# Routing by half batches instead of whole batches, with x added on TensorE

### Which function is being tuned?

```python
aw = aw[:, :, 0] - lam * aw[:, :, 1]
attn = jnp.einsum('bhts,bhsd->bhtd', aw, v)
normed = x32 * jax.lax.rsqrt(jnp.mean(x32 * x32, axis=-1, keepdims=True) + 1e-05)
attn = normed * subln_w * (1.0 - LAMBDA_INIT)
...
x = x + ga * jnp.einsum('bte,fe->btf', out, Wo)
h = _layernorm(x, axis=-1) * (1 + cb) + sb
logits = jnp.einsum('btd,ed->bte', h, router_w)
top_vals, top_idx = jax.lax.top_k(logits, 2)
...
x = x + gb * moe(h)
```

### What was edited?

The loop runs over 8 halves instead of 4 batches. While half n gets x added, is scaled and routed, half n+1 is joined, clamped and normed between those steps, and the positions of half n-1 are worked out. x is put into the PSUM sum of the product with `wog` by a matmul with the identity, and ScalarE copies the sum to `x1s`. The clamp is one instruction, and its factor of 1/8 is taken by the square. `modb` and `wog` have two buffers. GpSimd sends a half as soon as it has its positions, 3 scatters, then the root of the next half, then 5; `h2` waits for the scatters of its own buffer. The loads follow the same order by halves. The join, the choice, the rank and the norm are the old instructions under new names (`spread` is the old `add` without its addition).

```diff
+        modb = two("m_modb", [P, 3, E])
+        wog = two("m_wog", [P, CE, E])
...
+            load_o(0)
             rows(0)
+            load_o(1)
             for r in range(2):
...
+                load_x(r)
+            rows(1)
+            for n in range(1, N):
+                if 1 < n + 1 < N:
+                    sp.wait_ge(S["turned"], TT * n)
+                    load_o(n + 1)
...
+                if n + 1 < N:
+                    sp.wait_ge(S["x_added"], n)
+                    load_x(n + 1)
+                if n > 0 and n % 2 == 0 and n // 2 + 1 < B:
+                    sp.wait_ge(S["h2_ready"], n)
+                    rows(n // 2 + 1)
...
         @block.gpsimd
...
+            def send(n, which):
+                r = n % 2
+                for k, t in which:
+                    pool.indirect_dma_start(out=g["xg"], out_offset=bass.IndirectOffsetOnAxis(ap=pos[r][:, k * TT + t:k * TT + t + 1], axis=0),
+                                            in_=h2[r][:, t, :], in_offset=None).then_inc(sent[r], 16)
...
+            for n in range(N):
+                if n + 1 < N:
+                    number(n + 1, 6 + 2 * n)
+                pool.wait_ge(S["pos_ready"], n + 1)
+                pool.tensor_tensor(pcarry[:, n % 2:n % 2 + 1], g["neg_half"][:, 0:1], g["neg_half"][:, 0:1], ALU.mult).then_inc(S["carried"], 1)
+                send(n, pieces[:FIRST_SENT])
+                if n + 1 < N:
+                    root(n + 1)
+                send(n, pieces[FIRST_SENT:])
+            for r in range(2):
+                pool.wait_ge(sent[r], SENT * B)
+            pool.wait_ge(S["carried"], N)
...
         @block.tensor
...
+            def turn_an(n):
+                pe.wait_ge(S["an_ready"], n + 1)
+                if n > 1:
+                    pe.wait_ge(S["rank_taken"], n - 1 + FREE)
+                turn(an[n % 2], gen[n % 2], S["aT_ps"])
+            def wo(n):
+                r = n % 2
+                pe.wait_ge(S["aT_ready"], n + 1)
+                pe.wait_ge(S["wog_ready"], n // 2 + 1)
+                pe.wait_ge(x_in[r], 16 * (n // 2) + 16)
                 gv = gen[r][:].rearrange("p (t e) -> p t e", t=TT)
                 for t in range(TT):
+                    pe.matmul(gv[:, t, :], g["ident"][:], xs[r][:, t, :], start=True, stop=False)
                     for ce in range(CE):
...
+                        last = pe.matmul(gv[:, t, :], aT[r][:, ce, t * P:(t + 1) * P], wog[n // 2 % 2][:, ce, :], start=False, stop=(ce == CE - 1))
                 last.then_inc(S["wo_ps"], 1)
...
+            for t in range(TT):
+                turn_o(0, t)
+            turn_an(0)
+            for t in range(2):
+                turn_o(1, t)
+            for n in range(N):
+                wo(n)
+                if n + 1 < N:
+                    turn_o(n + 1, 2)
+                    turn_o(n + 1, 3)
+                turn_h(n)
+                logits(n)
+                if n + 1 < N:
+                    turn_an(n + 1)
+                if n + 2 < N:
+                    turn_o(n + 2, 0)
+                    turn_o(n + 2, 1)
+                rank(n)
             pe.wait_ge(S["pos_ready"], 2 * B)
...
         @block.scalar
...
+            def square(n):
+                r = n % 2
+                act.wait_ge(S["cl_ready"], n + 1)
+                act.activation(flat(tmp[r]), flat(tmp[r]), ACT.Square, scale=1.0 / 8).then_inc(S["sq_ready"], 1)
+                act.wait_ge(S["sse_ready"], n + 1)
+                act.activation(root[r][:], sse[r][:], ACT.Sqrt, scale=ROOT_SCALE * ROOT_SCALE * 4).then_inc(S["root_ready"], 1)
+            def keep_an(n):
+                act.wait_ge(S["aT_ps"], n + 1)
+                act.activation(aT[n % 2][:].rearrange("p c t -> p (c t)"), gen[n % 2][:], ACT.Copy).then_inc(S["aT_ready"], 1)
+            square(0)
+            keep_an(0)
+            for n in range(N):
+                r = n % 2
+                act.wait_ge(S["wo_ps"], n + 1 + FREE)
+                act.activation(x1s[:, n].rearrange("p t e -> p (t e)"), gen[r][:], ACT.Copy).then_inc(S["x_added"], 1)
+                act.wait_ge(S["shift_ready"], n + 1)
+                for t in range(TT):
+                    last = act.activation(tmp[r][:, t, :], x1s[:, n, t, :], ACT.Identity, bias=shift[r][:, t:t + 1], scale=rstd[r][:, t:t + 1])
+                last.then_inc(S["xn_ready"], 1)
+                if n + 1 < N:
+                    square(n + 1)
+                act.wait_ge(S["hT_ps"], n + 1)
+                act.activation(hT[r][:].rearrange("p c t -> p (c t)"), gen[r][:], ACT.Copy).then_inc(S["hT_ready"], 1)
+                if n + 1 < N:
+                    keep_an(n + 1)
...
         @block.vector
...
-                dve.tensor_tensor(x1s[:, n], gen[r][:].rearrange("p (t e) -> p t e", t=TT), xs[r][:], ALU.add).then_inc(S["x_added"], 1)
...
+            def clamp(n):
+                r = n % 2
+                dve.tensor_scalar(tmp[r][:].rearrange("p t (h c) -> p (t h) c", c=16), D[r][:], 8 * RANGE, -8 * RANGE, ALU.min, ALU.max).then_inc(S["cl_ready"], 1)
...
+            def spread(n):
+                r = n % 2
                 dve.wait_ge(S["x_added"], n + 1)
...
+            def shift_rows(n):
+                r, b = n % 2, n // 2
+                if n > 1:
+                    dve.wait_ge(sent[r], SENT * (n // 2))
+                dve.tensor_tensor(h2[r][:, :, 0:E], tmp[r][:], modb[b % 2][:, 1:2, :].broadcast_to(wide), ALU.add).then_inc(S["h2_ready"], 1)
...
-                    st.done(dve.tensor_scalar(tflat, D[r][:], 1.0 / 8, RANGE, ALU.mult, ALU.min))
-                    dve.tensor_scalar(tflat, tflat, -RANGE, None, ALU.max).then_inc(S["cl_ready"], 1)
...
+            for t in range(TT):
+                join(0, t)
+            clamp(0)
+            gain(0)
+            sums(0)
+            norm_heads(0)
+            for n in range(N):
+                more = n + 1 < N
                 if more:
+                    join(n + 1, 0)
+                if n:
+                    positions(n - 1)
                 if more:
+                    join(n + 1, 1)
+                    if n % 2 == 1:
+                        gain(n // 2 + 1)
+                spread(n)
                 if more:
+                    join(n + 1, 2)
+                shifts(n)
                 if more:
+                    join(n + 1, 3)
+                    clamp(n + 1)
+                scale_rows(n)
                 if more:
+                    sums(n + 1)
+                shift_rows(n)
+                if more:
+                    norm_heads(n + 1)
+                choose(n)
+            positions(N - 1)
```

More of the change, by code:

```diff
@@ L790, in route @@
         gen = [pb(c, f"m_gen{i}", [P, 1024]) for i in range(2)]
-        names = ("modb_in", "turned", "cl_ready", "sq_ready", "sse_ready", "root_ready", "aT_ready", "wog_ready",
+        names = ("turned", "cl_ready", "sq_ready", "sse_ready", "root_ready", "aT_ready", "wog_ready",
                  "var_ready", "rstd_ready", "h2_ready", "hT_ready", "iota_ready", "tri_ready", "x_added", "both_ready",
@@ L798, in route @@
         o_in = [sem(c, f"m_o_in{i}") for i in range(2)]
+        modb_in = [sem(c, f"m_modb_in{i}") for i in range(2)]
         x_in = [sem(c, f"m_x_in{i}") for i in range(2)]
@@ L802, in route @@
         FREE = 1
-        JOIN_STEPS = 3 * TT * 2
-        V_STEPS = JOIN_STEPS + 2 * (1 + 1 + 6 + 2 + 1 + 8 + 3)
+        N = 2 * B
+        FIRST_SENT = 3
         xv = g["x"].rearrange("b (u t p) e -> b u p t e", u=2, p=P)
@@ L811, in _ @@
         def _(sp):
[L812 to L819, removed]
-            def rows(b):
-                m = g["modd"][b:b + 1, 0:3 * E] if isinstance(b, int) else g["modd"][bass.ds(b, 1), 0:3 * E]
-                sp.dma_start(modb[:].rearrange("p k e -> p (k e)"), m.broadcast_to((P, 3 * E))).then_inc(S["modb_in"], 16)
@@ L825, in body, with load_o @@
[L825 to L834, removed]
+            def load_o(n):
+                b, r = divmod(n, 2)
+                sp.dma_start(os_[r][:], odv[b, :, :, r * BLK:(r + 1) * BLK]).then_inc(o_in[r], 16)
@@ L836, in _, with load_x @@
+            def load_x(n):
+                b, r = divmod(n, 2)
+                sp.dma_start(xs[r][:], xv[b, r]).then_inc(x_in[r], 16)
+            def rows(b):
+                sp.dma_start(modb[b % 2][:].rearrange("p k e -> p (k e)"), g["modd"][b:b + 1, 0:3 * E].broadcast_to((P, 3 * E))).then_inc(modb_in[b % 2], 16)
+            load_o(0)
             rows(0)
+            load_o(1)
             for r in range(2):
[L838 to L847, removed]
+                load_x(r)
[4 more added lines that the diff above has]
+                    load_o(n + 1)
+                if n == 1:
+                    for e in range(NEXP):
+                        sp.dma_start(g["w2s"][:, e], g["w2"][e].rearrange("(c p) e -> p c e", p=P)).then_inc(g["w_loaded"], 16)
+                if n + 1 < N:
[4 more added lines that the diff above has]
+                    rows(n // 2 + 1)
@@ L861, in _ @@
```

(192 more changed lines are left out.)

27 lines of the change are left out of this document (removed).

### Where does the old version spend its time?

One profiled execution on the slowest core, in us unless ns is written; L12 is line 12 of the kernel. 1 busy time (PEld: TensorE's weight loads), 2 busy tenths in 40 slices (PEclk: granted clock), 3 DMA queues, 4 the chain that ended last, 5 costly groups with the idle time before them and its releaser, 6 DMA issues. The chain is left out here.

```text
span 1979.6 us, 41448 instructions
## 1 busy us (share of the span) xinstructions
PE 1731.9 (87%) x15392; PEld 739.3 (37%) x15393; DVE 1579.0 (80%) x2306; ACT 1404.2 (71%) x2685; POOL 366.1 (18%) x591
## 2 busy tenths in 40 slices
PE   7798999999999999999999999997566538999991
PEld 5341222222222222222222222221455437888881
DVE  6588999999999999999999999992788744444446
ACT  4457999999999999998999999996111214444440
POOL 6650101011011010110101101000033332222220
PEclk9898999999999999999999999999766659999995
DMA  7665122112112112122212221101744212222217
GB/s 211 190 182 153 44 45 45 44 42 47 45 39 51 41 38 54 35 44 49 41 45 42 48 45 37 31 17 62 260 149 148 75 65 71 63 64 63 64 56 259
DMA packets 106594, 153.48 MB, mean 78 GB/s; under 512 B 23343, under 2 KB 72628, under 8 KB 106424
## 3 DMA queue, kind: packets, MB, share of 16 engines
q1 hardware_dynamic: 95672, 130.12, 25.1%
q0 software_dynamic: 6528, 16.89, 2.4%
q10 hardware_dynamic: 4224, 4.19, 0.6%
HBM read 90.32 MB, written 61.08 MB: 76 GB/s over the span
## 5 line engine op out<-in xcount | busy, mean ns | idle before, releaser
L585 DVE TENSOR_REDUCE a_negmax<-a_mps 128x1 f32<-128x1024 f32 x1024 | 1175.1, 1216 | 97.4 <-PE a_mps L443 96.5
L733 ACT ACTIVATE a_p<-a_ring 128x512 f32<-128x512 f32 x2048 | 1104.9, 598 | 69.4 <-PE a_ring L465 54.4
L478 PE MATMUL a_ring<-a_p,a_v 128*32 128x256 f32 x8192 | 656.7, 392 | 18.9 <-ACT a_oT L698 18.9
L465 PE MATMUL a_ring<-a_q,a_k 51*128 51x512 bf16 x2048 | 637.8, 384 | 17.9 <-DMA a_q<-a_mparts 12.5
L443 PE MATMUL a_mps<-a_k,a_q 48*128 48x512 bf16 x2048 | 630.6, 384 | 12.5 <-DMA a_v<-v_quads 9.3
L478 PEld LDWEIGHTS a_ring<-a_p,a_v 128*32 128x32 f32 x8192 | 163.7, 108 | 428.2 <-issue 250.1
L465 PEld LDWEIGHTS a_ring<-a_q,a_k 51*128 51x128 bf16 x2048 | 127.5, 94 | 474.7 <-ACT a_p L733 400.2
L377 POOL TENSOR_TENSOR a_mparts<-a_mrow,a_unit 16x128 bf16<-16x128 f32 x64 | 28.6, 448 | 1072.6 <-ACT a_mrow L690 1072.6
L1347 DVE TENSOR_SCALAR e_relu<-e_hps 128x512 f32<-128x512 f32 x73 | 50.5, 692 | 143.8 <-PE e_hps L1279 143.8
L1279 PE MATMUL e_hps<-e_xT,e_w 128*128 128x128 f32 x1168 | 148.5, 281 | 14.3 <-issue 13.1
L1279 PEld LDWEIGHTS e_hps<-e_xT,e_w 128*128 128x128 f32 x1168 | 137.4, 193 | 37.0 <-issue 33.0
(11 more groups left out here) (189 smaller groups left out, 1210.5 us busy)
## 6 DMA issues: line engine op xcount, KB each, us to landing
o_quads<-a_oT SPq DMA_DIRECT2D x32, 512.0 KB, 2.6
m_o<-o_quads SPq DMA_DIRECT2D x8, 2048.0 KB, 10.1
a_k<-k_parts SPq DMA_DIRECT2D x384, 32.0 KB
a_q<-q_parts SPq DMA_DIRECT2D x384, 32.0 KB
e_x<-x_rows SPq DMA_DIRECT2D x76, 129.5 KB, 2.1
v_quads<-p_vaug SPq DMA_DIRECT2D x8, 1024.0 KB, 5.8
a_v<-v_quads SPq DMA_DIRECT2D x32, 256.0 KB
c_yk<-y_pairs SPq DMA_DIRECT2D x8, 1024.0 KB, 7.5
```

The costliest lines, as they stand in the source:

```text
L465: pe.matmul(eps[e % 3][:], ks[q % NBUF][rows, f // 2, u % ST * P:(u % ST + 1) * P], qs[q % NBUF][rows, u // ST, f // 2, :], start=True, st ...
L478: last = pe.matmul(ops[32 * f:32 * f + VW, cols], vs[q % NBUF][:, i, (f // 2) * VW:(f // 2 + 1) * VW], probs[u % NPROB][:, f, cols], start ...
L585: dve.tensor_reduce(negmax[m % NMAX][:, col:col + 1], mps[i % 2][:], AX.X, ALU.max, negate=True).then_inc(mtaken[i % 2], 1)
L733: act.activation(probs[w % NPROB][:, f, :], eps[e % 3][:], ACT.Exp).then_inc(edone, 1)
```

### How long did it take before?

| | us |
|---|---|
| span; routing in it | 1979.6; from about 1378 to 1632.6 |
| busy over the span: PE, DVE, ACT, POOL | 1731.9, 1579.0, 1404.2, 366.1 |
| first join starts | 1390.2 |
| first x added, batches 0 and 1 | 1422.8, 1473.6 |
| positions of the last two halves ready | 1604.3, 1606.3 |
| scatters of these two halves, 16 | from about 1604.5 |
| tables ready | 1615.7 |
| first load of the experts issued | 1632.6 |

### What was predicted before the run?

The prediction took a closed loop per half to bound routing: 24.8 us plus 3.2 for the low clock, 28; 1457 + 7 x 28 = 1653 against 1632.6, 20 us slower, so 2002 us, range 1978 to 2013.

### Faster or slower?

Slower: a run takes 1.2% more time than it did.

The kernel became slower: a median of 2005.12 us (2003.35 to 2005.87, four runs) against 1981.06 us (1980.19 to 1984.13, four runs); the ratio is 1.012, 95% interval 1.0106 to 1.0133. The profiled execution took 2005.07 us, its span is 2003.3 us.

What follows compares the result with a forecast made beforehand.

Steps and rivals of the forecast that it cites:

- Off VectorE go the addition of x and a pass of the clamp, and this brings nothing: In routing, per half: VectorE loses the addition, 1.22 us and its gap, and a clamp pass, 0.7; the loop still gets longer.
- busy for 45.5 of 50.8 us: In routing of the kernel before: VectorE is busy for about 45.5 us of the 50.8 per pair of halves.
- The loop takes 24.8 us with TensorE at its high clock: In routing, per half: logits to x 10.3 us, x to h2 10.2, h2 to logits 4.3, together 24.8.
- The new gap leaves TensorE at the low clock, I add 3.2 us: In each half's loop: a gap of TensorE slows its turn from 1.04 to 1.97 us; 3.2 us added, 28 per half.
- 196 forecast: In routing: the seven periods after the first x is in place, 7 x 28 us.
- At the ends it gains: At routing's ends: first x about 7 us sooner; after the last half eight scatters instead of sixteen queue, 10.5 us.
- The other side: In routing: TensorE holds the high clock, loop 24.5 us or less, shorter ends kept, about 1977 us; faster by over 0.2%: 0.20.

### Why was the prediction right, and where a term was off?

The forecast was about 20 us slower, 2002 us; measured was 24.1 us slower, 2005.12 us. The sign and the mechanism hold, one term was too small.

**The main cause.** The new order makes routing a closed loop of one half: x in place, h2, logits, choice, rank, product with wo, next x in place. VectorE waits in it twice per half, for x and for the logits, and TensorE for h2, and TensorE's part runs mostly at the low clock, behind an idle time of 9.5 us. A half took 29.4 us from statistics to statistics; the kernel before gave out two halves every 50.8 to 51.1 us, 25.5 each. Seven periods at nearly 4 us more are 27 us, which is the 27.4 us by which the stage got longer. With TensorE's gaps filled with idle transposes the granted clock stayed at 1.00 from h2 to x, a half took 24.5 us and the kernel 1974.91 us. So the low clock of these gaps costs the kernel 30.2 us, more than the whole loss. The kernel before gets 9.0 us from such fillers (1972.05 us) and, by an estimate from what VectorE then still waits for TensorE (1.4 us a batch), about 4 us more from closer ones in its first three batches, because it works on two halves at once and hides most of TensorE's slow parts under VectorE's work. Even at the high clock the new order is no faster than the old one so treated (1972.07 to 1976.86 against 1969.03 to 1976.16 us), which was even filled less closely.

**"Off VectorE go the addition of x and a pass of the clamp, and this brings nothing": right.** With x added by VectorE again the kernel took 1990.72 us, 14.4 less. Identity passes (about 1.7 us a half at the high clock) and ScalarE's copy (1.02 us and a gap) had been put into the loop to take 1.23 us off an engine that waited over 6 us in each half. With two steps of VectorE merely exchanged, h2 ahead of the next half's sum of squares, it took 1996.59 us: what counts is on which side of h2 the work stands. For the addition itself the Trainium skill, "TensorE: Matmul & The Clock Gate", says under "What a matmul computes" that the accumulate flags mark the first and the last matmul of a group, which is how x could join the sum for wo. The trace agrees in the order: passes of x stand ahead of those of wo for each tile, and ScalarE copies one finished sum. The eight take about 1.7 us (wo alone 3.7 where VectorE adds x, with x 5.4). The forecast's "busy for 45.5 of 50.8 us" for VectorE is the period less its waits; by the profile it was busy for 42.7.

**"The loop takes 24.8 us with TensorE at its high clock": right.** With the clock held it took 24.5 us, of which 14.4 from statistics to logits and 10.1 from there to the next statistics; the forecast had 14.5 and 10.3.

**"The new gap leaves TensorE at the low clock, I add 3.2 us": right in kind, too small.** It costs 4.7 us a half (29.2 - 24.5, the first six periods of each). Only about 0.9 of the 3.2 us had a row behind it, the turn of h2, and the rest was given without one. That turn took 1.97 us for 1.09, as counted, but logits took 3.58 for 1.95, the turn of `an` 1.95 for 1.07 and two tiles 3.62 for 1.91: all at a granted clock of 0.50, up to the rank, 5.1 us more in all. Seven periods measured 205.5 us for 196 forecast; this step is the mis-sized one. The gains at the ends, 2 us larger than forecast, hid a part of it. The same page of the Trainium skill says under "What's actually happening" that half rate is the default of TensorE's clock and that activity releases it. The trace agrees: TensorE was at work for 10.5 of the 11.7 us at 0.50 before 0.97 was granted.

**"At the ends it gains": right.** From the first load to the first statistics 9.8 us less, the last half 3.2 less, the scatters behind it 6.6 less, since only eight instead of sixteen queue: 19.6 us in all, for about 17 forecast. The 46.9 us lost in between are larger than the longer periods explain (27), as about 19 of them only stand against these gains: the old order finished the statistics of its halves in pairs, close together.

**The other side, "TensorE holds the high clock and the loop closes in 24.5 us or less, about 1977 us":** it didn't come about by itself, the mean granted clock from 1400 to 1600 us was 0.70 as before the change; made by idle transposes, it gave 24.5 us and 1974.91 us.

### What carries over to other kernels?

When an order is cut into smaller pieces, add up the loop from one piece to the next over all engines, with TensorE at the clock it will have behind its gap, and compare it with the busiest engine's work: here 29 us against 21, which is the period less VectorE's waits. Moving work off an engine brings nothing by itself where that engine then waits in the loop, and it costs where the work lands in the loop: here 14.4 us. A cheap look is to exchange two steps of the same engine around the point at which another starts.

### What was not expected?

With 72 idle transposes put into the 9.5 us gap of each half TensorE was idle for only 1.7 and 1.1 us between long busy stretches, and still 6.8 us at a granted clock of 0.51 followed, beginning about 1 us after the second of these gaps, in the midst of dense work. With 94 transposes, which leave gaps of about 0.3 us, the clock stayed at 1.00 and the kernel went from 1996.51 to 1974.91 us. So filling most of the gap brought 8.6 us and filling it nearly whole 30.2.
